# Sigmoid from SiLU and tanh, routing in smaller portions, and copies moved to ScalarE in two expert loops

## The edit

The sigmoid of ScalarE is replaced: VectorE clips the logits to z <= -1 and to z >= -1, ScalarE takes SiLU of the one and tanh of half of the other, and VectorE forms the score as (1 + tanh) x SiLU / z x constant; that adds five VectorE steps and one ScalarE step a chunk. The routing steps start in block 3 with the clipping and go on from block 5 to 11 in portions of three dependent VectorE steps a block. The residual sum stays in block 4, where no routing step stands now, behind what else the block does; the statistics move from block 6 to one tile in each of the blocks 8 to 11. The normalized rows (four tiles) and the gates after their transpose are written by ScalarE, in blocks 0 and 2, and no longer by VectorE. The transposes of the gates go to bank G, in block 1 of the chunk that uses them, and no longer to bank M in block 11 of the chunk before. Left out of the diff below: five new small tiles, one new semaphore and its wait counts.

```diff
+        def normalize_scalar(act, nm, m):
+            act.wait_ge(nm.ready, 2 * nm.scalar_parts)
+            for j in range(TPC):
+                t = m * TPC + j
+                ins = nc.scalar.activation(
+                    xn4[:, j, :], x[:, bass.ds(t, 1), :].rearrange("p a d -> p (a d)"), ACT.Identity,
+                    bias=shift[:, bass.ds(t, 1), :].rearrange("p a b -> p (a b)"),
+                    scale=rstd[:, bass.ds(t, 1), :].rearrange("p a b -> p (a b)"))
+            return ins
...
-        PREP = ("norm", "key", "first", "key2", "second", "gates", "split", "gatesT")
-        LINKS = 12
+        PREP = ("z", "score", "first", "pick", "second", "last", "split", "rest")
+        LINKS = 15
+        SIGMOID_AT_MINUS_ONE = 1.0 / (1.0 + math.e)
         def prep_vector(v, s, mix, q, links, step, m, n0, par):
             bc = lambda a: a[:].broadcast_to([P, TPC, E])
-            if step == "norm":
+            if step == "z":
                 links.at(m)
-                if not (isinstance(m, int) and m == n0 and has_head(s)):
-                    wait_for(v, q.xT_ready, m)
-                    normalize(m - n0).then_inc(q.xn_ready, 1)
-            elif step == "key":
-                key = r["key"]
+                logits = M[:, 0:TPC * E].rearrange("p (t e) -> p t e", e=E)
+                v.wait_ge(q.logits_ready, m + 1)
+                nc.vector.tensor_scalar(r["zc"][:], logits, -1.0, None, ALU.min)
+                nc.vector.tensor_scalar(r["zm"][:], logits, -1.0, 0.5, ALU.max, ALU.mult).then_inc(q.z_ready, 1)
+                v.wait_ge(q.z_ready, m + 1)
+                links.link(nc.vector.reciprocal(r["rz"][:], r["zc"][:]))
+            elif step == "score":
                 v.wait_ge(q.score_ready, m + 1)
-                links.link(nc.vector.tensor_tensor(key[:], r["score"][:], route_bias[:], ALU.add))
-                links.link(nc.vector.tensor_reduce(r1s["m1"][:], key[:], AX.X, ALU.max))
-                links.link(nc.vector.tensor_tensor(r["eq"][:], key[:], bc(r1s["m1"]), ALU.is_equal))
+                links.link(nc.vector.scalar_tensor_tensor(out=r["rz"][:], in0=r["s1"][:], scalar=0.5 / SIGMOID_AT_MINUS_ONE, in1=r["rz"][:],
+                                                          op0=ALU.mult, op1=ALU.mult))
+                links.link(nc.vector.scalar_tensor_tensor(out=r["score"][:], in0=r["th"][:], scalar=1.0, in1=r["rz"][:], op0=ALU.add, op1=ALU.mult))
+                links.link(nc.vector.tensor_tensor(r["key"][:], r["score"][:], route_bias[:], ALU.add))
             elif step == "first":
+                links.link(nc.vector.tensor_reduce(r1s["m1"][:], r["key"][:], AX.X, ALU.max))
+                links.link(nc.vector.tensor_tensor(r["eq"][:], r["key"][:], bc(r1s["m1"]), ALU.is_equal))
                 links.link(nc.vector.scalar_tensor_tensor(out=r["c"][:], in0=r["eq"][:], scalar=-float(E), in1=iota[:], op0=ALU.mult, op1=ALU.add))
+            elif step == "pick":
                 links.link(nc.vector.tensor_reduce(r1s["i1"][:], r["c"][:], AX.X, ALU.min))
                 links.link(nc.vector.tensor_tensor(r["oh1"][:], r["c"][:], bc(r1s["i1"]), ALU.is_equal))
-            elif step == "key2":
                 links.link(nc.vector.scalar_tensor_tensor(out=r["key2"][:], in0=r["oh1"][:], scalar=-BIG, in1=r["key"][:], op0=ALU.mult, op1=ALU.add))
-                ins = nc.vector.tensor_reduce(r1s["m2"][:], r["key2"][:], AX.X, ALU.max)
-                links.link(ins)
+            elif step == "second":
+                links.link(nc.vector.tensor_reduce(r1s["m2"][:], r["key2"][:], AX.X, ALU.max))
                 links.link(nc.vector.tensor_tensor(r["eq"][:], r["key2"][:], bc(r1s["m2"]), ALU.is_equal))
-            elif step == "second":
                 links.link(nc.vector.scalar_tensor_tensor(out=r["c"][:], in0=r["eq"][:], scalar=-float(E), in1=iota[:], op0=ALU.mult, op1=ALU.add))
+            elif step == "last":
                 links.link(nc.vector.tensor_reduce(r1s["i2"][:], r["c"][:], AX.X, ALU.min))
                 links.link(nc.vector.tensor_tensor(r["oh2"][:], r["c"][:], bc(r1s["i2"]), ALU.is_equal))
-            elif step == "gates":
                 nc.vector.tensor_tensor(r["t"][:], r["oh1"][:], r["oh2"][:], ALU.add).then_inc(q.gates_ready, 1)
                 v.wait_ge(q.gates_ready, m + 1)
+            elif step == "split":
                 split_link(v, q, m, 0, nc.vector.tensor_tensor(r["g"][:], r["t"][:], r["score"][:], ALU.mult))
-            elif step == "split":
                 if not (isinstance(m, int) and m == 0):
                     v.wait_ge(q.gT_ready, 2 * m)
                 split_link(v, q, m, 1, nc.vector.tensor_copy(g24_b[:, :, 0:E], r["g"][:]))
                 split_link(v, q, m, 2, nc.vector.tensor_tensor(r["r1"][:], r["g"][:], g24_b[:, :, 0:E], ALU.subtract))
+            elif step == "rest":
                 split_link(v, q, m, 3, nc.vector.tensor_copy(g24_b[:, :, E:2 * E], r["r1"][:]))
                 split_link(v, q, m, 4, nc.vector.tensor_tensor(r["r2"][:], r["r1"][:], g24_b[:, :, E:2 * E], ALU.subtract))
                 nc.vector.tensor_copy(g24_b[:, :, 2 * E:3 * E], r["r2"][:]).then_inc(q.g24_ready, 1)
-            elif step == "gatesT":
-                v.wait_ge(q.gT_ready, 2 * m + 1)
-                nc.vector.tensor_scalar(gT[0:32, par, :], M[0:32, :], 1.0, None, ALU.mult).then_inc(q.gT_ready, 1)
...
-            def next_stats(n):
-                for j in range(TPC):
+            def next_stats(n, part=(0, TPC)):
+                for j in range(*part):
                     ins = tile_stats((n - n0) * TPC + j)
-                ins.then_inc(stats_done[s + 1], 1)
-            steps = {0: "norm", 4: "key", 5: "first", 7: "key2", 8: "second", 9: "gates", 10: "split", 11: "gatesT"}
+                if part[1] == TPC:
+                    ins.then_inc(stats_done[s + 1], 1)
+            steps = {3: "z", 5: "score", 6: "first", 7: "pick", 8: "second", 9: "last", 10: "split", 11: "rest"}
             def body(n, par, first, last):
                 for j in range(NB):
...
                     v.wait_ge(q.b_ready, b + 1)
                     wait_for(v, q.h_low_ready, b - NH + 1)
-                    if j == 6 and not first:
+                    if j == 8 and not first:
                         v.wait_ge(x_done[s + 1], n - n0)
                     nc.vector.tensor_tensor(hf[:, j % NH, :], factor[:, j % 2, :], B[j % 2][:], ALU.mult).then_inc(q.h_ready, 1)
-                    if j == 4 and not first:
-                        residual(n - 1)
-                    if j == 6 and not first:
-                        next_stats(n - 1)
                     if by_chunk(s) and j == 0 and n == 1:
                         chunk_norm_end(v, norm, (n + 1,))
                     if j in steps and not last:
...
                             chunk_norm_begin(v, norm, (n + 2,), ((stats_done[s], n + 3),))
                         if j == at[5]:
                             chunk_norm_end(v, norm, (n + 2,))
+                    if j == 4 and not first:
+                        residual(n - 1)
+                    if j >= 8 and not first:
+                        next_stats(n - 1, (j - 8, j - 7))
...
-                if step == "xf":
+                if step == "norm":
+                    wait_for(act, q.xT_ready, m)
+                    normalize_scalar(act, norm, m - n0).then_inc(q.xn_ready, 1)
+                elif step == "gatesT":
+                    act.wait_ge(q.gT_ready, 2 * m + 1)
+                    nc.scalar.copy(gT[0:32, par, :], G[0:32, :]).then_inc(q.gT_ready, 1)
+                elif step == "xf":
                     act.wait_ge(q.xT_ready, m + 1)
                     wait_for(act, q.x_parts_ready, m - 1)
...
                     wait_for(act, q.b_ready, (m - 1) * NB)
                     high_of(nc.scalar.copy, x_high[:, par, :], X[:]).then_inc(q.x_high_ready, 1)
                 elif step == "score":
-                    act.wait_ge(q.logits_ready, m + 1)
-                    wait_for(act, q.g24_ready, m)
-                    nc.scalar.activation(r["score"][:], M[:, 0:TPC * E].rearrange("p (t e) -> p t e", e=E), ACT.Sigmoid).then_inc(q.score_ready, 1)
-            steps = {1: "xf", 3: "score"}
+                    act.wait_ge(q.z_ready, m + 1)
+                    nc.scalar.activation(r["s1"][:], r["zc"][:], ACT.Silu)
+                    nc.scalar.activation(r["th"][:], r["zm"][:], ACT.Tanh).then_inc(q.score_ready, 1)
+            steps = {0: "norm", 1: "xf", 4: "score"}
...
                         high(n - 1, NB - 1)
                     if j == LAG - 1 and not first:
                         out_copy(n - 1)
+                    if j == 2:
+                        prep("gatesT", n, par)
                     if j in steps and not last:
                         prep(steps[j], n + 1, 1 - par)
                     if by_chunk(s) and n + 2 < CHUNKS and j == HOOKS[0 if first else 1][4]:
...
             if by_chunk(s):
```

(15 more changed lines are left out.)

## The program it belongs to

```python
def _L1_ffn_ref(x, w12, w3, shared_w1, shared_w2, shared_w3, router_w, expert_bias):
    xf = x.reshape(-1, d)
    shared = jax.nn.silu(xf @ shared_w1.T) * (xf @ shared_w2.T) @ shared_w3.T
    scores = jax.nn.sigmoid(xf @ router_w.T)
    _, top_idx = jax.lax.top_k(scores + expert_bias, TOP_K)
    mask = jax.nn.one_hot(top_idx, N_EXPERTS, dtype=xf.dtype).sum(axis=-2)
    gates = scores * mask
    h12 = jnp.einsum('td,ehd->teh', xf, w12)
    h1, h2 = jnp.split(h12, 2, axis=-1)
    h = jax.nn.silu(h1) * h2 * gates[:, :, None]
    routed = jnp.einsum('teh,edh->td', h, w3)
    return (shared + routed).reshape(b, s, d)

x = x + 0.5 * _L1_ffn_ref(_layernorm(x, axis=-1), ...)   # the fourth layer, and again the sixth
```

## Where the time went without the edit

| what | us |
|---|---|
| median of 3 executions | 1895.61 (1892.15 to 1898.16) |
| the profiled execution | 1894.22 |
| its span | 1892.4 |
| TensorE matmul busy (PE) | 1247.1 (66%) |
| VectorE busy (DVE) | 1265.2 (67%) |
| ScalarE busy (ACT) | 720.8 (38%) |
| GpSimd busy (POOL) | 845.5 (45%) |
| SiLU in the two loops, line 560, x192 | 115.1 |
| product with the gate row, line 455, x128 | 87.7 |
| product with bank B, line 489, x128 | 88.0 |

### One profiled run, no edit

One profiled execution on the slowest core, in us unless ns is written; L12 is line 12 of the kernel. 1 busy time (PEld: TensorE's weight loads), 2 busy tenths in 40 slices (PEclk: granted clock), 3 DMA queues, 4 the chain that ended last, 5 costly groups with the idle time before them and its releaser, 6 DMA issues. The chain is left out here.

```text
span 1892.4 us, 23603 instructions
## 1 busy us (share of the span) xinstructions
PE 1247.1 (66%) x6114; PEld 927.9 (49%) x6177; DVE 1265.2 (67%) x4089; ACT 720.8 (38%) x1409; POOL 845.5 (45%) x843
## 2 busy tenths in 40 slices
PE   4059679999999939937889989710001000799998
PEld 4048546667766728825667654400001000576766
DVE  7225376676676635536788766489999997466765
ACT  2136444444444416725655635400000000355554
POOL 3755570333220134547766540045555553255554
PEclk9999878898998959968999999855555555799999
DMA  9123210000000013310000006900001002000000
GB/s 338 47 73 108 75 34 1 23 23 20 15 19 5 12 40 89 95 45 24 18 16 12 1 1 126 163 0 1 1 1 46 1 1 45 0 6 11 6 11 12
DMA packets 85250, 73.98 MB, mean 39 GB/s; under 512 B 18111, under 2 KB 78915, under 8 KB 83588
## 3 DMA queue, kind: packets, MB, share of 16 engines
q1 hardware_dynamic: 76068, 55.59, 11.5%
q0 software_dynamic: 8192, 16.79, 3.0%
q10 hardware_dynamic: 864, 0.20, 0.1%
HBM read 37.43 MB, written 35.13 MB: 38 GB/s over the span
## 5 line engine op out<-in xcount | busy, mean ns | idle before, releaser
L346 POOL TENSOR_TENSOR s_h_low<-s_hf,s_h_high 128x512 fp32r<-128x512 f32 (+1 forms) x288 | 353.3, 1232 | 331.4 <-ACT s_h_high L342 330.7
L1860 POOL DMA_INDIRECT slots_in<-s_queries,s_to_slot x128 | 128.1, 1001 | 362.1 <-DVE s_to_slot L1810 325.8
L342 ACT CAST s_h_high<-s_hf 128x512 fp32r<-128x512 f32 (+1 forms) x288 | 170.3, 591 | 44.9 <-DVE s_hf L489 25.4
L560 ACT ACTIVATE s_ga<-bank 128x512 f32<-128x512 f32 x192 | 115.1, 600 | 177.2 <-PE bank L622 176.8
L1013 ACT ACTIVATE s_scratch<-bank,s_negm 128x128 f32<-128x128 f32 (+1 forms) x320 | 108.6, 410 | 162.2 <-DVE s_negm L1099 161.6
L620 PE MATMUL bank<-s_x_high,s_m_high 128*128 128x512 f32 x384 | 162.0, 422 | 0.0
L621 PE MATMUL bank<-s_x_low,s_m_high 128*128 128x512 f32 x384 | 156.1, 407 | 0.0
L622 PE MATMUL bank<-s_x_high,s_m_low 128*128 128x512 f32 x384 | 154.9, 403 | 0.0
L1375 PE MATMUL bank<-s_wo,s_scratch 128*128 128x128 f32 x64 | 13.0, 395 | 206.5 <-DMA s_scratch<-by_channel_o 206.5
L890 PE MATMUL bank<-s_scratch 128*128 128x512 f32 x224 | 133.3, 679 | 0.9 <-ACT s_scratch L994 0.9
L1642 POOL TENSOR_TENSOR s_qS<-s_m_memory,s_scratch 128x2048 f32<-128x2048 f32 x16 | 64.9, 4058 | 150.5 <-DVE s_m_memory L1570 150.5
(11 more groups left out here) (285 smaller groups left out, 3445.6 us busy)
## 6 DMA issues: line engine op xcount, KB each, us to landing
s_qS<-slots_in SPq DMA_DIRECT2D x32, 256.0 KB, 3.1
slots_out<-s_ab_s SPq DMA_DIRECT2D x32, 256.0 KB, 2.4
slots_in<-s_hf SPq DMA_DIRECT2D x5, 1024.0 KB, 10.9
s_m_weights<-m_weights SPq DMA_DIRECT2D x3, 1024.0 KB, 10.9
s_m_weights<-m_weights SPq DMA_DIRECT2D x1, 2304.0 KB
s_x<-x SPq DMA_DIRECT2D x4, 512.0 KB, 10.3
slots_in<-s_queries,s_to_slot POOLq DMA_INDIRECT x128
s_qS<-slots_in SPq DMA_DIRECT2D x16, 128.0 KB, 2.3
```

The lines of the kernel that those rows point to most:

```text
L342: return copy(high, whole)
L346: return eng.tensor_tensor(low, whole, high.bitcast(F32), ALU.subtract)
L560: nc.scalar.activation(ga[:, j % 2, :], A[j % 2][:], mix.func).then_inc(q.ga_ready, 1)
L1860: nc.gpsimd.indirect_dma_start(slots_in, bass.IndirectOffsetOnAxis(to_slot[:, t, k:k + 1], 0), xn_ring[:, m, t % TPC, :], None).then_inc(q ...
```

## Forecast, written ahead of the run

TensorE sets the pace in both expert loops, idling regularly only before gate matmuls: 18.0 and 11.4, together 29.4 us. Most should go, less some 4 us: 1895.6 - 25 = 1870 us, 8 times in 10 between 1859 and 1886.

## Measured

Run time went down by 1.5%.

The changed kernel takes 1867.23 us (median of 4 executions, 1864.28 to 1868.47) against 1896.88 us before (median of 4, one execution more than in the table ahead of the change): a ratio of 0.9845, 95% interval 0.9822 to 0.9868, or 29.65 us less. The profiled execution has a span of 1866.1 us against 1892.4.

What follows compares the result with a forecast made beforehand.

Steps and rivals of the forecast that it cites:

- SiLU and tanh should need no reload between them: ScalarE in both loops: the change should end the sigmoid's two table loads of 1.28 us that hold up block 4's SiLU.
- The second loop's waits, 11.4 us: TensorE's idle time before gate matmuls in the second expert loop, 11.4 us in sum, expected to go for the most part.
- the 1.76 counted: Second loop, per chunk: waits of 0.55 and 1.21 us; seven chunks give 12.3 us, near the 11.4 us.
- The slow third routing step, 0.94 us: Block 4, second loop: last of three routing steps VectorE does before reading the next gate, 0.94 us long.
- the rows' move as room on VectorE: Normalized rows: VectorE loses 1.24 us of work, for which ScalarE has room.
- The first loop's waits, 18.0 us: TensorE's waits before gate matmuls in the first loop, 18.0 us in sum, longest 2.5; most expected to go.
- The 4 us put down for blocks 8 to 11: Some 4 us off the gain, for statistics beside three steps in blocks 8 to 11 and steps slow as the 0.94 us one.
- The strongest way to a slower kernel: Tanh shares no table with SiLU; blocks 0 to 4 delayed about 0.5 us a chunk: 1903 us; slower by over 0.3%: 0.05.
- the 25 forecast: Whole kernel: gain of 25 us, most of 29.4 us of waits less some 4 us, from 1895.6 to 1870 us.

## Looking back

### Why the prediction was right, and which terms were off

The time was right: 1870 us was predicted, 1867.23 measured, and the main cause is the one forecast. Each of seven chunks in a loop kept TensorE waiting twice in front of a gate matmul: once because ScalarE changed its table for the sigmoid and back, and once because VectorE did the residual sum and three routing steps before it read the next gate. The last of these steps was slow because it ended only with GpSimd's subtraction (below). In the kernel before, taking the reload away alone (SiLU in the sigmoid's place) gave 11 us and 0.71 us a chunk in the second loop; moving the routing steps out of that block alone gave 11.0 us by the medians, 13.5 by the ratio, and 1.38 us a chunk; both together gave 20.7 us by the ratio and 2.04 us a chunk. In the second loop the two waits are independent and add. The rest of the 29.65 us is mostly the opening of the second loop: with rows and gates both put back on VectorE the changed kernel took 1879.28 us, and its opening was 7.1 us longer.

- **"SiLU and tanh should need no reload between them": right.** Sixteen loads for the sigmoid became two, both at a loop's start, and the loads in front of the blocks' SiLU fell from 22 to 7, the ones behind the first loop's square roots. Each took 1.28 us. The Trainium skill (ScalarE: Activation LUTs, section What ACT_TABLE_LOAD costs) states about 1283 ns for a load of any set and a drain of about 1380 ns more for every switch; the trace agrees on the load and shows no such drain: in the kernel before the sigmoid's load starts 0.02 us behind the end of the step ahead of it (1771.01 and 1771.03 us), and the sigmoid 0.02 us behind the load (1772.33).
- **The second loop's waits, 11.4 us: too small a term.** The loop gave 18.56 us. The profile's idle time understates what a wait costs: a 512-column matmul is shown 0.40 us long while the next one starts after 0.23, so the wait shown as 0.55 us had moved the gate matmul to 0.94 us after its forerunner, and cost 0.94 - 0.23 = 0.71; the other, shown as 1.21, cost 1.60 - 0.23 = 1.37. Their sum, 2.08, is what the runs gave back, not the 1.76 counted. The forerunners of the two gate matmuls (1775.28 and 1778.97 us) in the kernel before:

```profile
1774.34 0.40 PE L622 MATMUL bank<-s_x_high,s_m_low 128*128 128x512 f32 x1
...
1777.37 0.39 PE L622 MATMUL bank<-s_x_high,s_m_low 128*128 128x512 f32 x1
```

- **The slow third routing step, 0.94 us: the size was right, its cause was not asked.** VectorE's three routing steps in block 4 ran from 1776.66 to 1778.04 us, 1.38 us, which is the whole of the second wait. The same step takes 0.19 us where no subtraction of GpSimd runs beside it; here, and at 1.32 us in the kernel without the reload, it ended within 0.05 us of one. So some 0.75 of the 1.37 us is an overlap with GpSimd, by an estimate from these rows (0.94 - 0.19); that the subtraction is what holds the step is argued from its ends and not shown by a run without it. In the first loop, where the step took up to 1.68 us, it would be up to 1.49. In the changed kernel's second loop the step takes 0.19 us.
- **The opening of the second loop: not counted.** It gave 5.37 us. In the kernel before, TensorE waited 3.44 us there for the second chunk's rows, which VectorE wrote only behind the whole routing of the first chunk and the copy of its gates. The prediction saw the rows' move as room on VectorE, which was worth little by itself: with the rows alone put back the kernel took 1869.8 us, within the noise of the changed kernel, with an opening of 62.42 us and 0.24 us more a chunk. With the gates put back too the opening was 68.70 us, so the gates' move is enough for most of this term; the rows' move without the gates' was not run.
- **The first loop's waits, 18.0 us, expected to go for the most part: too large a term.** From that loop's first transposes to the end of the layer behind it 11.65 us went, and 12.0 us of such waits still stand. The routing steps left block 4, but the norm's steps stay there, and in three chunks one of them now takes up to 1.96 us, until GpSimd's subtraction ends, where before it was the routing step. With the norm's steps moved one block earlier the time, 1870.18 us, did not change beyond the noise: a 1.02 us wait behind the table load and a 2.04 us wait behind another held step took the place of a 2.4 us wait.
- **The 4 us put down for blocks 8 to 11: not seen in the second loop.** There each block has three steps and a tile's statistics, and its gate matmuls do not wait at all. The slow steps that this term also named are in the first loop, in the point above.
- **The strongest way to a slower kernel**, tanh in another table than SiLU, did not come.

So the total was right with wrong terms: about 7 us more than counted came from the second loop, about 6 us less from the first, and the 4 us taken off were not needed. The first two nearly cancel; that the gain, 29.65 us, came so near the 25 forecast is in part luck.

### What to carry to other kernels

Where one engine sets the pace and another must hand back a single buffer once a block, give every block its share of the side work: here the three steps in a full block cost their whole length, 1.38 us, and in blocks with room they cost nothing that the gate matmuls show. Ask of each small step how long it is alone (0.19 us here) and what it ends with when it is longer. Count the loss of a wait from the starts of the instructions around it, not from the idle time shown, where ends of pipelined matmuls are modelled. Look at the opening of a loop apart from its period: there, work that one engine did in order for two chunks was shared between two engines, and a wait of 3.44 us went.

### What the runs showed of the hardware

- A VectorE instruction on 128x4 elements with two inputs in SBUF took 1.96 us instead of 0.16, and another 1.91: both started while GpSimd issued an indirect DMA, and both ended with the subtraction that GpSimd did next (977.14 against 977.11, 987.18 against 987.15). A routing step on 128x32 elements with two inputs in SBUF took 0.94 and 1.32 us instead of 0.19 and ended with a subtraction too, with no indirect DMA beside it. The Trainium skill (SBUF — State Buffer, section SBUF: two separate sides) says that such a VectorE instruction and a GpSimd instruction that reads SBUF exclude each other, and that the loser is blocked for the whole instruction; the trace agrees on the ends. Why the 128x4 steps were held before the subtraction's own start, 0.66 and 0.60 us, is not shown: beside another indirect DMA (976.93 us, kernel before) a step with two inputs took its usual 0.16 us (977.51).
- TensorE's granted clock in the second loop's opening: 0.50 of full speed (1.2 GHz) in the first products, before and after the change (1631 to 1636 us, 1624 to 1629 us). In the changed kernel TensorE goes on after 0.22 us idle and has 1.00 from 1630 us on. Where it stood idle for 3.44 us at this point it came back at 1.2 GHz: 0.72 in the next 5 us in the kernel before, and 0.50, then 0.62 and only then 1.00, in the changed kernel with rows and gates both on VectorE. Behind a wait of 1.25 us (rows alone put back) it had 1.00 from 1626 to 1631 us. The same wait of 3.44 us thus went with an opening of 66.94 us in one kernel and 68.70 in the other, against 61.57 without it.
